# The later norms' reciprocal roots as a power on GpSimd, and one product of the q and k weights in self-attention

### What does this kernel compute?

```python
def _layernorm(x, axis=-1, eps=1e-05):
    m = jnp.mean(x, axis=axis, keepdims=True)
    v = jnp.var(x, axis=axis, keepdims=True)
    return (x - m) / jnp.sqrt(v + eps)
...
def _L1_attn_ref(x, w_qkv, w_fc, b_fc, gamma, beta):
    scaling = DIM ** (-0.5)
    qkv = jnp.einsum('bsd,ed->bse', x, w_qkv)
    q, k, v = jnp.split(qkv, 3, axis=-1)
    att = jax.nn.softmax(jnp.einsum('bqd,bkd->bqk', q, k) * scaling, axis=-1)
    y = jnp.einsum('bqk,bvd->bqd', att, v)
    y = jnp.einsum('bqd,ed->bqe', y, w_fc) + b_fc
    h = x + y
    mu = jnp.mean(h, axis=-1, keepdims=True)
    var = jnp.var(h, axis=-1, keepdims=True)
    return (h - mu) * jax.lax.rsqrt(var + LN_EPS) * gamma + beta
...
x = _layernorm(x + _L0_attn_ref(...))    # causal attention; its input is normed too
x = _layernorm(x + _L0_xattn_ref(...))   # random features, over the context
x = _layernorm(x + _L0_ffn_ref(...))     # gated, in block-wise FP4
x = _layernorm(x + _L1_attn_ref(...))    # the self-attention above
x = _layernorm(x + _L1_xattn_ref(...))   # cross-attention in a window
x = _layernorm(x + _L1_ffn_ref(...))     # one of eight experts
```

### What was edited?

For norms 1 to 7, the logarithm, the exponential and the Newton step go. GpSimd adds epsilon to the variance and raises it to the power -0.5, each in one instruction on 128x4 values, and VectorE is left with the product for the bias. Norm 4 (inside self-attention) does not form that bias any more. In self-attention the scores q k^T are taken as x (Wq^T Wk) x^T: the preparation turns the weights of q and k, multiplies them once and keeps the 128x128 product, x is multiplied by it, and the turned x itself stands where k stood. The matmul for k and its copy to SBUF go, and the small product of the summed v with the weights `fc` moves behind the first tile of scores.

```diff
+        lnv, seed = each("lnv", [P, T]), each("seed", [P, T])
+        nt = each("nt", [P, 3, T])
+        veps = each("veps", [P, 8, T])
+        mhalf = sb("mhalf", [P, T])
...
+        qk1, qkT1 = WM("qkv1")[:, 0:D], XQ[1][:, 0:2, :]
...
+            nc.gpsimd.memset(mhalf[:, :], -0.5).then_inc(pads_set, 1)
...
+            def rstd_of(k):
+                def unit(b):
+                    n_veps[0] += 1
+                    pool.wait_ge(var_ready[b], k + 1)
+                    if n_veps[0] == 1:
+                        pool.wait_ge(pads_set, B + 2)
+                    nc.gpsimd.tensor_scalar(out=veps[b][:, k, :], in0=mv[b][:, k, :, 1], scalar1=EPS, scalar2=None,
+                                            op0=ALU.add).then_inc(veps_ready, 1)
+                    pool.wait_ge(veps_ready, n_veps[0])
+                    nc.gpsimd.tensor_tensor(out=rstd[b][:, k, :], in0=veps[b][:, k, :], in1=mhalf[:, :],
+                                            op=ALU.pow).then_inc(rstd_ready[b], 1)
+                return unit
...
+            run({"out_p": rstd_of(1), "perf_o": rstd_of(2), "d3": rstd_of(3), "self_h": rstd_of(4),
+                 "norm4_end": rstd_of(5), "x_p": rstd_of(6), "norm7": rstd_of(7),
...
-
-            def seed_of(k):
-                def unit(b):
-                    act.wait_ge(var_ready[b], k + 1)
-                    rsqrt_seed(mv[b][:, k, :, 1], C("eps"), lnv[b][:, k, :], seed[b][:, k, :]).then_inc(seed_ready[b], 1)
-                return unit
...
+                copy(qkT1[:, u, :], PS[:, 6 + u, FF:FF + D])
                 copy(wguT[:, 4 * u:4 * u + 4, :], PS[:, 6 + u, 0:FF].rearrange("p (c r) -> p c r", c=4)).then_inc(wT_ready, 1)
...
+                copy(qk1[:, :], PS[:, 6, FP:FP + D]).then_inc(wqk_ready, 1)
...
+                    if t == 1:
+                        act.wait_ge(qk1_ps[b], 3)
                         copy(YP[b], bank(b, 3)[:, P:2 * P]).then_inc(yp_ready[b], 1)
...
-                    dve.wait_ge(seed_ready[b], k + 1)
-                    y, v = seed[b][:, k, :], mv[b][:, k, :, 1]
-                    STT(out=nt[b][:, k, 2, :], in0=mv[b][:, k, :, 0], scalar=-1.0, in1=y, op0=ALU.mult, op1=ALU.mult)
-                    newton(y, v, EPS, (nt[b][:, k, 0, :], nt[b][:, k, 1, :]), rstd[b][:, k, :])
-                    STT(out=nbias[b][:, k, :], in0=nt[b][:, k, 1, :], scalar=1.5, in1=nt[b][:, k, 2, :], op0=ALU.add,
-                        op1=ALU.mult).then_inc(norm_ready[b], 1)
+                    dve.wait_ge(rstd_ready[b], k + 1)
+                    if k:
+                        STT(out=nbias[b][:, k, :], in0=mv[b][:, k, :, 0], scalar=-1.0, in1=rstd[b][:, k, :], op0=ALU.mult,
+                            op1=ALU.mult).then_inc(norm_ready[b], 1)
+                    else:
+                        y, v = seed[b][:, :], mv[b][:, 0, :, 1]
+                        STT(out=nt[b][:, 2, :], in0=mv[b][:, 0, :, 0], scalar=-1.0, in1=y, op0=ALU.mult, op1=ALU.mult)
+                        newton(y, v, EPS, (nt[b][:, 0, :], nt[b][:, 1, :]), rstd[b][:, 0, :])
+                        STT(out=nbias[b][:, 0, :], in0=nt[b][:, 1, :], scalar=1.5, in1=nt[b][:, 2, :], op0=ALU.add,
+                            op1=ALU.mult).then_inc(norm_ready[b], 1)
+                        dve.wait_ge(norm_ready[b], 1)
                     if dst:
-                        dve.wait_ge(norm_ready[b], k + 1)
                         for t in range(TH):
                             TS(out=dst[b][:, t, :], in0=src(b)(t), scalar1=mv[b][:, k, t, 0:1], scalar2=rstd[b][:, k, t:t + 1],
                                op0=ALU.subtract, op1=ALU.mult).then_inc(ready[t // TH][b], 1)
...
             def self_qk(b):
                 dve.wait_ge(qk1_ps[b], 2)
-                nc.vector.tensor_copy(K1[b], bank(b, 2)).then_inc(k1_ready[b], 1)
-                dve.wait_ge(qk1_ps[b], 3)
                 nc.vector.tensor_copy(SVB[b], bank(b, 3)[:, 0:1].broadcast_to([P, P])).then_inc(k1_ready[b], 1)
...
-                norm_scale(4)(b)
-                dve.wait_ge(norm_ready[b], 5)
+                dve.wait_ge(rstd_ready[b], 5)
                 dve.wait_ge(xb_ready[b], 2)
                 for t in range(T):
                     last = STT(out=G4[b][:, t, :], in0=HS[1][b][:, t, :], scalar=mv[b][:, 4, t, 0:1], in1=WM("gamma"), op0=ALU.subtract, op1=ALU.mult)
+                    if t == 0:
+                        last.then_inc(norm_ready[b], 1)
...
+                last = turn(PS[:, 6 + u, FF:FF + D], WM("qkv1")[:, u * D:(u + 1) * D])
...
+                mm(PS[:, 6, FC * P:(FC + 1) * P], qkT1[:, 0, :], qkT1[:, 1, :])
...
-                        pe.wait_ge(wT_ready, 3)
+                        pe.wait_ge(wqk_ready, 1)
...
-                w = WM("qkv1")
-                mm(bank(b, 1), w[:, 0:D], XT[3][b][:, :]).then_inc(qk1_ps[b], 1)
-                mm(bank(b, 2), w[:, D:2 * D], XT[3][b][:, :]).then_inc(qk1_ps[b], 1)
-                mm(bank(b, 3)[:, 0:1], w[:, 2 * D:3 * D], sumx[b][:, :]).then_inc(qk1_ps[b], 1)
+                if b == 0:
+                    pe.wait_ge(wqk_ready, 1)
+                mm(bank(b, 1), qk1[:, :], XT[3][b][:, :]).then_inc(qk1_ps[b], 1)
+                mm(bank(b, 3)[:, 0:1], WM("qkv1")[:, 2 * D:3 * D], sumx[b][:, :]).then_inc(qk1_ps[b], 1)
 
             def self_s(t):
                 def unit(b):
                     if t == 0:
-                        pe.wait_ge(k1_ready[b], 2)
-                        mm(bank(b, 3)[:, P:2 * P], SVB[b], WM("fc")).then_inc(qk1_ps[b], 1)
                         pe.wait_ge(q1_ready[b], 1)
                     if t == 3:
                         pe.wait_ge(yp_ready[b], 1)
-                    mm(bank(b, t), Q1[b][:, t * P:(t + 1) * P], K1[b]).then_inc(s1_ps[b], 1)
+                    mm(bank(b, t), Q1[b][:, t * P:(t + 1) * P], XT[3][b][:, :]).then_inc(s1_ps[b], 1)
+                    if t == 0:
+                        pe.wait_ge(k1_ready[b], 1)
+                        mm(bank(b, 3)[:, P:2 * P], SVB[b], WM("fc")).then_inc(qk1_ps[b], 1)
                 return unit
```

More of the change, by code:

```diff
@@ L139, in build @@
                              ("QKT", [2, G, S]), ("Vpad", [T, H0, STRIP])],
-                            [("Q1", [S]), ("K1", [S]), ("E1", [T, S]), ("XB", [T, D]), ("XBE", [T, D]),
+                            [("Q1", [S]), ("E1", [T, S]), ("XB", [T, D]), ("XBE", [T, D]),
                              ("G4", [T, D]), ("YA", [2, NE // 2, D]), ("SVB", [P]), ("YP", [P])]])
@@ L163, in build @@
         ONT = [m[0:INNER, 0, 1] for m in odd["QKT"]]
-        Q1, K1, E1, XB, XBE, G4, YA = (odd[n] for n in ("Q1", "K1", "E1", "XB", "XBE", "G4", "YA"))
+        Q1, E1, XB, XBE, G4, YA = (odd[n] for n in ("Q1", "E1", "XB", "XBE", "G4", "YA"))
         XQ, SG, HQT, hn, hm = (even[n] for n in ("XQ", "SG", "HQT", "hn", "hm"))
@@ L172, in build @@
         stats, mv = each("stats", [P, 8, T, 6]), each("mv", [P, 8, T, 2])
-        lnv, seed, rstd, nbias = (each(n, [P, 8, T]) for n in ("lnv", "seed", "rstd", "nbias"))
-        nt = each("nt", [P, 8, 3, T])
+        rstd, nbias = (each(n, [P, 8, T]) for n in ("rstd", "nbias"))
+        lnv, seed = each("lnv", [P, T]), each("seed", [P, T])
+        nt = each("nt", [P, 3, T])
+        veps = each("veps", [P, 8, T])
+        mhalf = sb("mhalf", [P, T])
         ss, lnq, seedq, rq = (each(n, [P, T, 16]) for n in ("ss", "lnq", "seedq", "rq"))
@@ L223, in build @@
         dve_order, act_order = sem("dve_order"), sem("act_order")
-        var_ready, seed_ready, norm_ready = sems("var_ready"), sems("seed_ready"), sems("norm_ready")
+        var_ready, rstd_ready, norm_ready = sems("var_ready"), sems("rstd_ready"), sems("norm_ready")
+        veps_ready = sem("veps_ready")
         qkv_ps, ss_ready, seedq_ready = sems("qkv_ps"), sems("ss_ready"), sems("seedq_ready")
@@ L247, in build @@
         qk1_ps, q1_ready, k1_ready = sems("qk1_ps"), sems("q1_ready"), sems("k1_ready")
+        wqk_ready = sem("wqk_ready")
         yp_ready, s1_ready = sems("yp_ready"), sems("s1_ready")
@@ L332, in _ @@
             nc.gpsimd.memset(onesb[:, :], 1.0)
+            nc.gpsimd.memset(mhalf[:, :], -0.5).then_inc(pads_set, 1)
+            n_veps = [0]
             nc.gpsimd.memset(Vblk[:, :, :, :], 0.0).then_inc(pads_set, 1)
+            def rstd_of(k):
[10 more added lines that the diff above has]
+                return unit
             def parts(g):
@@ L393, in self_T @@
                 add_row(b, 3, XBE, "beta")
-            run({"parts0": parts(0), "parts1": parts(1), "att": att, "flush": flush, "h0": h(0), "h1": h(1), "h2": h(2), "h3": h(3),
+            run({"out_p": rstd_of(1), "perf_o": rstd_of(2), "d3": rstd_of(3), "self_h": rstd_of(4),
+                 "norm4_end": rstd_of(5), "x_p": rstd_of(6), "norm7": rstd_of(7),
+                 "parts0": parts(0), "parts1": parts(1), "att": att, "flush": flush, "h0": h(0), "h1": h(1), "h2": h(2), "h3": h(3),
```

(13 more changed lines are left out.)

### What did one profiled run look like?

The page is one execution under the profiler, slowest core; times in us unless marked ns, Lnnn a source line. Parts: engine busy times, 40 slices in busy tenths (PEclk is TensorE's granted clock), DMA queues, the critical chain, the costliest instruction groups (busy, mean ns, idle before and its releaser), DMA issues.

```text
span 234.8 us, 2781 instructions
## 1 busy us (share of the span) xinstructions
PE 163.8 (70%) x813; PEld 90.5 (39%) x813; DVE 161.8 (69%) x589; ACT 107.4 (46%) x264; POOL 67.5 (29%) x117
## 2 busy tenths in 40 slices
PE   0605796898899955582597688478657768789930
PEld 0503342344333341451367345434345536534410
DVE  2677988891563257989689767898795354569873
ACT  3555667815456525172452416317254117255542
POOL 2422425411163200002557375032002000025670
PEclk9999999965699985569579659959855555999995
DMA  5940000000000000000000000000000000000003
GB/s 179 273 107 1 0 0 4 0 0 1 3 0 1 3 0 0 0 0 0 0 1 4 0 0 0 0 0 0 4 0 0 0 0 3 0 0 0 1 0 89
DMA packets 3025, 3.97 MB, mean 17 GB/s; under 512 B 169, under 2 KB 2602, under 8 KB 2883
## 3 DMA queue, kind: packets, MB, share of 16 engines
q1 hardware_dynamic: 3011, 3.80, 5.8%
HBM read 3.28 MB, written 0.52 MB: 16 GB/s over the span
## 4 chain that ended last, share of the span: by engine, by line
DVE 44%; PE 39%; ACT 9%; issue 4%; POOL 2%; DMA 1%; ACTq 0%
PE PS L952 29%; PE PS L955 8%; DVE stats L630 5%; DVE mv L633 2%; DVE odd L273 2%; DVE even L659 2%; ACT xbuf L425 2%; DVE hq L660 2%; DVE nt L623 1%; DVE ha L652 1%; DMA xbuf<-x_dram 1%; DVE even L882 1%; DVE hbuf L933 1%; DVE mxx L879 1%; ACT lnv L413 1%
## 5 line engine op out<-in xcount | busy, mean ns | idle before, releaser
L344 POOL TENSOR_SCALAR_AFFINE_SELECT PR<-PR 128x256 f32<-128x256 f32 x32 | 16.4, 517 | 36.8 <-ACT PR L483 36.5
L952 PE MATMUL PS<-PR,odd 128*32 128x512 f32 (+3 forms) x128 | 25.1, 474 | 0.8 <-POOL PR L344 0.5
L483 ACT ACTIVATE PR<-PS 128x1024 f32<-128x1024 f32 (+3 forms) x32 | 21.5, 703 | 8.1 <-PE PS L952 8.1
L952 PE MATMUL PS<-odd 64*128 64x512 bf16 (+4 forms) x80 | 20.4, 414 | 1.5 <-ACT odd L410 1.2
L955 PE MATMUL PS<-cst,even 128*90 128x128 f32 (+1 forms) x56 | 13.8, 406 | 9.7 <-ACT even L563 5.9
L413 ACT ACTIVATE lnv<-mv,cst 128x4 f32<-128x4 f32 x16 | 4.8, 297 | 32.8 <-DVE mv L633 32.8
L410 ACT ACTIVATE even<-PS 128x384 f32<-128x384 f32 (+3 forms) x22 | 11.0, 513 | 17.6 <-PE PS L955 17.6
L358 POOL TENSOR_TENSOR even<-even,hr 128x352 f32<-128x352 f32 x8 | 6.3, 787 | 35.7 <-DVE hr L654 35.7
L952 PE MATMUL PS<-wguT,xtbuf 128*128 128x352 f32 x32 | 13.9, 597 | 3.6 <-ACT xtbuf L410 3.6
L952 PE MATMUL PS<-we,xtbuf 128*128 128x512 f32 x32 | 16.4, 591 | 0.0
L383 POOL TENSOR_TENSOR odd<-odd 128x256 f32<-128x256 f32 x8 | 5.8, 726 | 32.0 <-ACT odd L410 32.0
(11 more groups left out here) (184 smaller groups left out, 389.1 us busy)
## 6 DMA issues: line engine op xcount, KB each, us to landing
wm<-wmid_dram SPq DMA_DIRECT2D x1, 1075.0 KB, 9.2
xbuf<-x_dram SPq DMA_DIRECT2D x2, 256.0 KB, 4.1
we<-wexp_dram SPq DMA_DIRECT2D x1, 512.0 KB, 11.9
out_dram<-hbuf SPq DMA_DIRECT2D x2, 256.0 KB, 2.3
wg<-wgu_dram SPq DMA_DIRECT2D x1, 352.0 KB
ebf<-ebias_dram SPq DMA_DIRECT2D x1, 260.0 KB
cst<-consts_dram SPq DMA_DIRECT2D x1, 217.5 KB, 3.1
wd<-wdn_dram SPq DMA_DIRECT2D x1, 176.0 KB, 10.0
```

What stands on the lines that cost most here:

```text
L344: nc.gpsimd.affine_select(out=p, in_=p, pattern=[[0, 2], [1, P]], compare_op=ALU.is_ge, fill=0.0, base=0, channel_multiplier=-1).then_inc( ...
L483: nc.scalar.activation(PR[:, n % SLOTS, :, 0:w], PS[:, 2 * (n % 2):2 * (n % 2) + 2, 0:w], ACT.Exp, scale=8.0).then_inc(exp_done, 1)
L952: return nc.tensor.matmul(out_, lhsT, rhs, start=start, stop=stop, skip_group_check=True)
```

### How long did it take before?

| | us |
|---|---|
| median of 3 runs | 236.25 (236.18 to 237.87) |
| the profiled execution | 236.53 |
| its span in the trace | 234.8 |
| busy: TensorE, VectorE, ScalarE, GpSimd | 163.8, 161.8, 107.4, 67.5 |
| share of the chain that ended last: VectorE, TensorE, ScalarE, GpSimd | 44%, 39%, 9%, 2% |

### Faster or slower?

The edit saved 1.4% of the run time.

The kernel after takes 235.93 us, the kernel before 237.04 us (medians of 20 executions each). The ratio of after to before is 0.9863, 95% interval 0.9824 to 0.9903: faster by 1.4%, which of 236.25 us is 3.2 us. Ratios and their intervals in this document compare only the executions within 1.5% of the quickest of each kernel (of the changed kernel 7 of 20, 231.91 to 235.34 us), while the medians are over all. Forecast were 6.25 us (236.25 - 230.0), so the gain is about half of it by the ratio, and between the medians it is 1.1 us. The profiled execution of the changed kernel took 237.87 us, with a mean granted TensorE clock of 0.786, so stages of the traces are compared here, and not their whole spans.

The account below looks back on a forecast made before the run. The prediction took the kernel to be bound by the latency of short steps handed between engines; 4 + 2.6 + 1.5 - 1.7 = 6.4 us saved gave about 230 us, predicted 230.0 us, range 225.0 to 236.0.

Parts of the forecast that it names:

- each norm gets 0.5 us shorter: Norms: two GpSimd instructions, allowed 0.7 us plus 0.15 us for bias and handing over, replace 1.34 us; saves some 0.5 us.
- about eight of the fourteen norms are waited for: Norms: about eight of the fourteen seem to lie on the chain of waits, so the saving per norm gives 4 us.
- nothing else in the norms counts: Norms: the sum holds only the 4 us from shorter norms on the chain, and no other term for them.
- The term of 4 us: Norms: some 0.5 us saved a norm, on about eight of fourteen norms, gives 4 us.
- self-attention's scores start 2.6 us earlier in sample 0: Self-attention, sample 0: without k's matmul and copy the scores could start near 135.5 instead of 138.14, a gain of 2.6 us.
- sample 1 gains another 1.5 us: Self-attention, sample 1: VectorE is still busy with the other sample, so the gain is counted as 1.5 us.
- the preparation costs 1.7 us: Preparation: three ScalarE copies at 0.37 us, two transposes and a product, all in a serial stretch, cost 1.7 us.
- a power that is slow on GpSimd: Norms, rival: at 2 us each, eight norms lose 10 us, kernel some 244 us; slower by over 1% given 0.12.

Follow-up runs that it names:

- the changed kernel's second trace: The changed kernel run once more without an edit, beside other runs on the same chip: median 237.02 us of four executions, the profiled one 237.01 us.

### Why was the prediction wrong in size?

The forecast was 6.25 us faster, and the change brings 1.4%, 3.2 us (1.1 us between the medians of all executions). **The main cause of the gain is VectorE's work that fell away from the norms, and not a shorter norm.** With the norm part alone the kernel ran at 0.9889 of the time before; with the same power on GpSimd, but the Newton step left on VectorE behind the scaling, at 1.0054, and with ScalarE's old work left in as well at 1.0021. So the relief is worth 1.3 to 1.6% (3.1 to 3.9 us of 236.25), and what else the norm part does costs 0.2 to 0.5% (of which the 0.2% is within its interval of nothing).

1. *That each norm gets 0.5 us shorter.* This step failed, in its sign. It allowed 0.7 us for the two instructions on GpSimd, with 0.19 us for one by the slope of sums of 128 and 256 columns and something on top for the power; they took 0.23 and 1.04 us. From the last aggregate to the later half of the scaling pass 1.67 us where GpSimd is free, against 1.34 before, so an exposed norm loses 0.3 us. A product of the same shape took 0.20 us: the slope was right for sums and products, and the power is five times as dear. The other half of the step, that about eight of the fourteen norms are waited for, held: with a product in place of the power the stretch from the first of these norms to the last shrank from 154.55 to 147.13 us, which is the 0.84 us between power and product for about nine of the thirteen norms in it. (That kernel took 0.9574 of the time before; in its trace 4 us of the difference lie ahead of the first power, where TensorE's granted clock was higher.)

2. *That nothing else in the norms counts.* This step was left out of the sum and carries the gain. Some norms are not waited for: VectorE has other work in its order until long after the variance is known. There the latency through ScalarE or GpSimd is free, and the five small VectorE instructions stand on the path. In sample 0's norm 7 the bias and the Newton step held VectorE for 1.38 us before, the bias for 0.19 us after; of these 1.2 us, 0.6 us were left at the next aggregate. The term of 4 us came out at 1.1%, 2.6 us, by a mechanism that the forecast did not have, so that its sign was right is luck.

3. *That self-attention's scores start 2.6 us earlier in sample 0 and that this is kept.* The first half was right: 5.35 us between projections and scores became 2.76. The second failed: the reduction over the scores stands behind the other sample's FFN steps in VectorE's order and started at 143.84, 4.9 us behind the first score matmul, where 2.5 us passed before; counted from the aggregate of norm 3 it starts at 11.92 us instead of 12.02. With the weights' product alone, 1.24 of the 2.6 us are left at the next norm.

4. *That sample 1 gains another 1.5 us.* This failed. From norm 3 to norm 4 of this sample pass 18.44 and 19.40 us in two traces of the changed kernel, before 19.18. The scores do start sooner, 7.0 and 7.3 us behind norm 3's aggregate instead of 10.0, but two things take this back. VectorE's order has norm 5 of the other sample ahead of the reduction over the scores and waits there 1.3 us for the power, so that the reduction starts 10.4 us behind the aggregate in both traces, before 11.1. And TensorE ran the first score tile at a granted clock of 0.50 where before it was 1.00: one tile in 2.08 us, before two in 1.94. With k's matmul gone TensorE did less ahead of them. The Trainium skill, in "TensorE: Matmul & The Clock Gate", part 1, says that the clock has two levels and follows how busy TensorE has been; the two stretches agree with it. That the missing matmul lowered the clock was not tried by itself. With the weights' product alone these scores did not start sooner at all (10.0 us): ScalarE's copy of q stands there behind the logarithm for the other sample's norm 5.

5. *That the preparation costs 1.7 us.* Nearly right: from its first transposes to those that wait for all of it pass 5.32 us instead of 4.02, 1.3 us more; the three copies took 0.28, 0.28 and 0.27 us, where the forecast took 0.37. In the changed kernel's second trace and in that of the weights' product alone, the next norm is aggregated 2.3 us later, with a lower clock in between (0.87 and 0.88 between 63 and 75 us, before 0.97 between 62 and 73).

Points 3 to 5 together were to give 2.4 us; the weights' product alone brought 0.6%, 1.3 us, and between the medians of all executions nothing. The parts multiply to 0.9889 x 0.9943 = 0.983, which lies within the interval of the whole (0.9824 to 0.9903).

The rival named ahead, a power that is slow on GpSimd, was half right: it was slow enough to lengthen each exposed norm, though at 1.04 us and not at 2, and the relief of VectorE outweighed it.

### What carries over to other kernels?

Where small steps are moved from one engine to another, count two things by themselves: the latency, which is paid only where the result is waited for, and the instructions that leave an engine's fixed order, which are gained wherever that engine is behind. Price an operation by its own kind: here the slope of sums said nothing of a power. An earlier start is kept only if the next engine in line is free then; look up what stands ahead of its next step.

### What did the runs show of the hardware?

A power on GpSimd takes 1.04 us for 128x4 values, a product of the same shape 0.20 us and a sum with a constant 0.23 us.

Two small VectorE instructions waited out GpSimd's long ones. In the timeline of the kernel before, two steps of a Newton iteration on 128x4 values, elsewhere 0.16 us each, beside GpSimd's two sums of 128x512:

```profile
152.33 2.49 POOL L376 TENSOR_TENSOR odd<-xbuf,wm 128x512 f32<-128x512 f32 x2 [5.80 <-ACT xbuf L425]
152.35 1.26 DVE L623 SCALAR_TENSOR_TENSOR nt<-nt,seed 128x4 f32<-128x4 f32 x1
...
153.64 1.19 DVE L624 SCALAR_TENSOR_TENSOR rstd<-nt,seed 128x4 f32<-128x4 f32 x1
```

They end as the sums end, at 153.6 and 154.8. The Trainium skill, in "GPSIMD Engine Reference", section 1, says that GpSimd and VectorE share their SBUF interfaces and contend where a VectorE instruction has two SBUF inputs; these steps have two, and the trace agrees.
